# An earlier shared-expert add, two more fixed expert blocks and smaller zero writes in a Mamba and mixture-of-experts kernel

## What was changed

Three things change. In the tail, VectorE's `add_shared(t - 10)` stands ahead of `first_norm(t)` instead of behind it and behind the router. `NFIX` becomes a number of each cut: 18 instead of 16 on the even cores, 16 as before on the odd ones. The zero buffers in HBM shrink from 384 to 128 rows, and the zero rows are written in pieces of 128 rows, one every three steps, instead of one block of `RB` rows every eight steps; on even cores these are 126 pieces instead of 44 blocks, on odd cores 68 instead of 34.

```diff
-    def __init__(self, PK, NK, RB, QT):
+    def __init__(self, PK, NK, RB, NFIX, QT):
...
-FIRST = Cut(0, KCUT, 384, 9)
-SECOND = Cut(KCUT, KALL, 256, 20)
+FIRST = Cut(0, KCUT, 384, 18, 9)
+SECOND = Cut(KCUT, KALL, 256, 16, 20)
...
-ZROWS = max(c.RB for c in (FIRST, SECOND))
+ZROWS = 128
...
-        NCLR = NBLK + NBLK - NFIX
+        NCLR = (NBLK + NBLK - NFIX) * JT
...
-            sy.dma_start(out=zb16.rearrange("(a p) c -> p a c", p=128),
-                         in_=g_b[0][:].rearrange("p (o c) -> p o c", o=1)
-                         .broadcast_to([128, ZROWS // 128, D])).then_inc(s_zt, 16)
+            sy.dma_start(out=zb16, in_=g_b[0][:]).then_inc(s_zt, 16)
...
-                if i < NBLK:
-                    sy.dma_start(out=xs[i * RB:(i + 1) * RB, :], in_=zb16[0:RB, :]).then_inc(s_xz, 16)
+                if i < NBLK * JT:
+                    sy.dma_start(out=xs[i * 128:(i + 1) * 128, :], in_=zb16).then_inc(s_xz, 16)
                 else:
-                    b = NFIX + i - NBLK
-                    sy.dma_start(out=ys[b * RB:(b + 1) * RB, :], in_=zb32[0:RB, :]).then_inc(s_xz, 16)
+                    i += (NFIX - NBLK) * JT
+                    sy.dma_start(out=ys[i * 128:(i + 1) * 128, :], in_=zb32).then_inc(s_xz, 16)
...
-                if k >= 2 and s % 8 == 5 and 8 * (k - 2) + s // 8 < NCLR:
-                    clear_rows(8 * (k - 2) + s // 8)
+                i = (st - 2 * NSTEP) // 3
+                if k >= 2 and st % 3 == 1 and i < NCLR:
+                    clear_rows(i)
...
             for t in range(NT):
+                if t > SHLAG:
+                    add_shared(t - SHLAG - 1)
                 first_norm(t)
...
                     if t == GROUPS[g][-1] + 5:
                         take_ranks(g)
-                if t > SHLAG:
-                    add_shared(t - SHLAG - 1)
             add_shared(NT - SHLAG - 1)
```

More of the change, by code:

```diff
@@ L26 @@
 EPS = 1e-5
-NFIX = 16
 SW = 20
@@ L46 @@
 class Cut:
-    def __init__(self, PK, NK, RB, QT):
-        self.PK, self.NK, self.RB, self.QT = PK, NK, RB, QT
+    def __init__(self, PK, NK, RB, NFIX, QT):
+        self.PK, self.NK, self.RB, self.NFIX, self.QT = PK, NK, RB, NFIX, QT
         self.NT = (NK - PK) * TA // 128
@@ L331, in programs @@
     def programs(cut):
-        PK, NK, NT, RB, NBLK, NTHR = cut.PK, cut.NK, cut.NT, cut.RB, cut.NBLK, cut.NTHR
+        PK, NK, NT, RB, NBLK, NFIX, NTHR = cut.PK, cut.NK, cut.NT, cut.RB, cut.NBLK, cut.NFIX, cut.NTHR
         NQ, NR0, NS = 4 * NK, PK * NSTEP, NK * NSTEP
@@ L718, in sp_front @@
             sy.wait_ge(s_init, 6)
-            sy.dma_start(out=zb16.rearrange("(a p) c -> p a c", p=128),
-                         in_=g_b[0][:].rearrange("p (o c) -> p o c", o=1)
-                         .broadcast_to([128, ZROWS // 128, D])).then_inc(s_zt, 16)
+            sy.dma_start(out=zb16, in_=g_b[0][:]).then_inc(s_zt, 16)
             for h in range(2):
-                sy.dma_start(out=zb32[:, h * 512:(h + 1) * 512].rearrange("(a p) c -> p a c", p=128),
-                             in_=g_b[0][:].bitcast(F32).rearrange("p (o c) -> p o c", o=1)
-                             .broadcast_to([128, ZROWS // 128, 512])).then_inc(s_zt, 16)
+                sy.dma_start(out=zb32[:, h * 512:(h + 1) * 512], in_=g_b[0][:].bitcast(F32)).then_inc(s_zt, 16)
             def clear_rows(i):
                 sy.wait_ge(s_zt, 48)
-                if i < NBLK:
-                    sy.dma_start(out=xs[i * RB:(i + 1) * RB, :], in_=zb16[0:RB, :]).then_inc(s_xz, 16)
-                else:
-                    b = NFIX + i - NBLK
-                    sy.dma_start(out=ys[b * RB:(b + 1) * RB, :], in_=zb32[0:RB, :]).then_inc(s_xz, 16)
+                if i < NBLK * JT:
+                    sy.dma_start(out=xs[i * 128:(i + 1) * 128, :], in_=zb16).then_inc(s_xz, 16)
+                else:
+                    i += (NFIX - NBLK) * JT
+                    sy.dma_start(out=ys[i * 128:(i + 1) * 128, :], in_=zb32).then_inc(s_xz, 16)
             for st in range(NS):
```

## The computation

```python
x_and_res = x @ W_in                      # 1024 -> 2 * 2048
xi = silu(conv4(xi) + conv_b)
BC, delta = xi @ W_xproj, softplus(xi @ W_dt + b_dt)
h = h * exp(d_i * A) + d_i * B_i * u_i    # 16 states for each of 2048 channels, over 4096 positions
y = (sum_n(h * C_i) + xi * D_param) * silu(res)
u = layernorm(x + y @ W_out)
s = softmax(u @ centroids.T + expert_biases)         # 16 experts, the best two
routed = sum over the two experts of gate * (u @ Wr[e].T + br[e])
shared = (sum of two experts u @ Ws[e].T + sum(bs)) / 2
out = layernorm(u + routed + shared)
```

## Where the time went without the edit

| what | before |
|---|---|
| median of three runs | 3759.04 us |
| the profiled execution's own time | 3739.9 us |
| its span on the slowest core (core 6) | 3738.3 us |
| spans of the even cores 0, 2, 4, 6 | 3698.1, 3692.0, 3715.2, 3738.3 us |
| spans of the odd cores 1, 3, 5, 7 | 3592.7, 3601.3, 3569.0, 3585.1 us |
| mean granted TensorE clock, core 6 / core 3 | 0.866 / 0.791 |
| expert tiles evacuated (L1680) on cores 0, 2, 4 / core 6 / odd cores | 51 / 54 / 32 |
| busy share on core 6: PE, DVE, ACT, POOL | 71%, 71%, 46%, 61% |
| core 6, 3000 to 3100 us: PE, DVE, POOL busy, clock | 66.89, 26.37, 0 us, 0.81 |
| core 6, zero writes: `xs` x30 of 768 KB, `ys` x14 of 1536 KB | first issued at 659.1 us, last at 2012.1 us |

### Its profile

One profiled execution on the slowest core, in us unless ns is written; L12 is line 12 of the kernel. 1 busy time (PEld: TensorE's weight loads), 2 busy tenths in 40 slices (PEclk: granted clock), 3 DMA queues, 4 the chain that ended last, 5 costly groups with the idle time before them and its releaser, 6 DMA issues.

```text
span 3738.3 us, 49945 instructions; the slowest of 8 cores (3569.0 to 3738.3 us)
## 1 busy us (share of the span) xinstructions
PE 2655.9 (71%) x12135; PEld 1441.1 (39%) x12186; DVE 2640.3 (71%) x1957; ACT 1737.0 (46%) x4144; POOL 2277.4 (61%) x1269
## 2 busy tenths in 40 slices
PE   5377878787776777768787987878767865569710
PEld 4244534444443344334343543535323322234300
DVE  1288889789786787878988989989995433312236
ACT  2255555555654555546556565665542211012135
POOL 1487878788776777867878988888881000320022
PEclk8698989899888898989898988989988888879865
DMA  8843626658476577588695542514132221279647
GB/s 167 233 122 107 176 55 153 158 144 198 119 161 156 118 171 171 130 176 200 133 243 156 153 119 61 155 51 118 33 119 76 69 68 40 82 277 344 252 177 273
DMA packets 168194, 552.51 MB, mean 148 GB/s; under 512 B 18874, under 2 KB 75802, under 8 KB 149426
## 3 DMA queue, kind: packets, MB, share of 16 engines
q1 hardware_dynamic: 136562, 405.70, 36.2%
q0 software_dynamic: 31328, 143.37, 18.1%
HBM read 522.92 MB, written 182.55 MB: 189 GB/s over the span
## 4 chain that ended last, share of the span: by engine, by line
PE 28%; DVE 27%; issue 18%; DMA 17%; ACT 7%; SPq 1%; POOL 1%; DVEq 1%; ACTq 0%; POOLq 0%
DVE PP L1086 20%; PE PP L835 10%; DMA RA<-wbx 5%; PE PP L790 4%; PE PP L820 4%; PE PP L1360 4%; DMA RA<-wbd 3%; DVE hb L1092 3%; PE PP L1251 3%; ACT PP L950 2%; DMA RA<-W_inx 1%; DMA ys<-r 1%; DMA r<-xs 1%; DMA r<-ys,posi 1%; DMA wbx<-RA 1%
## 5 line engine op out<-in xcount | busy, mean ns | idle before, releaser
L614 POOL TENSOR_TENSOR hb<-du,bcl 128x1020 f32<-128x1020 f32 x704 | 1641.0, 2351 | 343.0 <-PE PP L835 334.7
L835 PE MATMUL PP<-hb,sid 128*128 128x512 f32 x2816 | 1392.7, 632 | 265.1 <-ACT PP L984 127.1
L1086 DVE TENSOR_TENSOR_SCAN PP<-PP,hb 128x1024 f32<-128x1024 f32 x572 | 1308.5, 2288 | 301.9 <-ACT hb L970 195.1
L835 PEld LDWEIGHTS PP<-hb,sid 128*128 128x128 f32 x2816 | 535.1, 205 | 829.2 <-issue 822.0
L950 ACT ACTIVATE PP<-dring,negA 128x1020 f32<-128x1020 f32 x704 | 773.2, 1098 | 0.9
L1092 DVE TENSOR_TENSOR hb<-PP,bcl 128x1024 f32<-128x1024 f32 x572 | 700.8, 1225 | 62.3 <-DVE PP L1086 3.7
L790 PE MATMUL PP<-xb,RA 128*128 128x256 bf16 x2816 | 378.4, 293 | 220.2 <-DMA RA<-wbx 91.3
L963 ACT ACTIVATE carry<-PP 128x4 f32<-128x4 f32 x572 | 98.1, 171 | 771.8 <-DVE hb L1092 771.1
L820 PE MATMUL PP<-xib,RA 128*128 128x256 bf16 x2816 | 359.3, 284 | 133.0 <-DMA RA<-wbd 64.2
L790 PEld LDWEIGHTS PP<-xb,RA 128*128 128x128 bf16 x2816 | 291.6, 105 | 374.4 <-issue 325.9
L523 POOL TENSOR_TENSOR hb<-hb,bcl 128x1024 f32<-128x1024 f32 x132 | 310.5, 2352 | 145.7 <-ACT carry L963 145.5
(11 more groups left out here) (156 smaller groups left out, 1903.8 us busy)
## 6 DMA issues: line engine op xcount, KB each, us to landing
RA<-wbx SPq DMA_DIRECT2D x160, 512.0 KB, 4.9
RA<-wbd SPq DMA_DIRECT2D x80, 1024.0 KB, 7.5
bcl<-bc_hbm SPq DMA_DIRECT2D x176, 256.0 KB, 7.7
wre<-Wre POOLq DMA_DIRECT2D x16, 2048.0 KB, 21.4
ys<-r SPq DMA_DIRECT2D x54, 512.0 KB
xs<-zb SPq DMA_DIRECT2D x30, 768.0 KB, 8.2
ys<-zb SPq DMA_DIRECT2D x14, 1536.0 KB, 14.2
RA<-wbc SPq DMA_DIRECT2D x80, 256.0 KB, 3.9
```

Source lines behind the costliest of these rows:

```text
L614: ge.tensor_tensor(ct3(hb[st % NB][:])[:, :, 1:TA], ct3(du[q % 2][:])[:, :, 1:TA], bcl[n][:, 1:TA].rearrange("p (o t) -> p o t", o=1) .bro ...
L835: mm = te.matmul(YB[:, zb * 512:(zb + 1) * 512], sid128[:], hb[st % NB][:, zb * 512:(zb + 1) * 512], start=False, stop=(n == NST - 1), ski ...
L1086: ve.tensor_tensor_scan(out=hout, data0=dec[b], data1=hb[st % NB][:], initial=0.0, op0=ALU.mult, op1=ALU.add).then_inc(s_scan, 1)
```

## Timing with the edit

Run time went down by 4.1%.

| | before | after |
|---|---|---|
| median | 3757.51 us (4 runs) | 3596.68 us (3588.65 to 3598.58, 4 runs) |
| profiled execution's own time | 3739.9 us | 3598.11 us |
| its span | 3738.3 us (core 6) | 3596.5 us (core 3) |
| ratio | | 0.9588, 95% interval 0.9541 to 0.9635 |

The account below looks back on a forecast made before the run. Core 6 was to fall from 3738 to about 3580 us and core 4 from 3715 to about 3590 us, leaving the ten-tile cores (core 3: 3601 us) as bound, perhaps 5 us less; predicted 3605 us, range 3570 to 3645 us.

Parts of the forecast that it names:

- expert blocks: Expert stage, even cores: eighteen fixed blocks save core 6 about 45 us; seventeen-block cores trade about 40 us for two of 12.8 us.
- zero pieces: Zero-row writes in front of the weight loads: nearly the same bytes in shorter pieces, put at minus 10 us, an estimate.
- three router detours: Layer-norm loop of the twenty-two-tile cores, where a router group lies between tiles: the earlier add saves some 6 us each.
- loop term: Layer-norm loop from tile 10, twenty-two-tile cores: eleven periods save about 8 us each, with the router detours minus 105 us.
- The rival: In-order queue: frequent zero pieces hold up weight loads, 1.3 us per issue, front plus 160 us, time 3760 us; slower 0.01.
- The forecast for the odd cores: Ten-tile cores, loop and block count unchanged: core 3 has 3601 us, with perhaps 5 us from the smaller pieces.

## Review

### Why the prediction was right, and which of its terms were off

The forecast was 3605 us in a range of 3570 to 3645 us; the kernel took 3596.68 us, a ratio of 0.9588 (0.9541 to 0.9635). Even cores are those with twenty-two tiles, odd ones those with ten; of the even ones core 6 needs eighteen expert blocks and the others seventeen.

**The main cause is the place of the shared add.** Moved ahead of the norm and alone, it brought the slowest core from 3740.6 to 3618.7 us, 122 us, where the whole change ended 147 us lower, at 3593.6 us, in runs of another occasion. It took 120 us off the even cores with seventeen blocks; the fixed blocks alone took off 4 us and the zero pieces alone 16 us, together the 140 us that the whole change took off these cores. The shared product of a tile writes the bank pair that the add of the tile before must first empty. That add stood in VectorE's program behind the norm of the current tile, and the norm cannot begin before the current projection is done. So TensorE finished a projection and then stood still for the norm and the add. Two lines of the trace of core 6 before show this order on VectorE: the add that opens the norm (L1498) starts 0.17 us behind the end of the projection, the shared add (L1510) only behind the norm.

```profile
3040.24 1.23 DVE L1498 TENSOR_TENSOR basb<-PP,basb 128x1024 f32<-128x1024 f32 x1 [13.93 <-PE PP L1251]
...
3045.61 1.22 DVE L1510 SCALAR_TENSOR_TENSOR basb<-basb,PP 128x1024 f32<-128x1024 f32 x1
```

The next shared product of TensorE starts at 3047.36 us, after 6.66 us of standing. With the add first, it runs while the projection does. In the trace the period of a tile without a router group fell from 20.5 to 11.9 or 12.6 us, 12.3 us on the mean of four tiles; 12.3 us is what the forecast had added up from the durations of the projection (7.1 us), transpose, scores and the shared product.

**Norm, not router.** With the add placed behind the norm but ahead of the router group, TensorE still stood 6.3 us per tile and the gain was 29 us on the even cores with seventeen blocks instead of 120 us. The forecast had put the three router detours at some 18 us of the total. In the traces four tiles with one detour take 88.8 us before and 81.9 us with the add placed so, which makes 21 us for three; the rest of the 29 us (error 4 us) is not accounted for.

**The clock came back with the wait.** The wait cost more than its length: behind 6.66 us of standing the first seven matmuls took 3.19 us, 456 ns each, which is the lower of the two clock levels (1.2 GHz), and without the wait eight take 1.90 us, the 2.4 GHz level. From the start of a tile's shared product to the next projection core 6 needs 6.1 us before and 4.3 us after, so the lower clock added 1.8 us to the wait of 6.66 us. The granted clock of core 6 over the same 100 us (2960 to 3060 us) rose from 0.81 to 0.99. By the Trainium skill, page "TensorE: Matmul & The Clock Gate", section "HAM oscillation — how this bites in real kernels", a loop in which TensorE waits long enough in every round starts each round's work on the slow clock; the trace of before agrees, with 3.19 us for the first seven matmuls behind each of its twelve waits of 6 to 13 us.

**The loop term was right, and the gain was larger than the loop.** Forecast was minus 105 us. With the add alone, cores 0, 2 and 4 lost 101 us on the mean from the first to the last projection (348 to 247 us), another 7 us up to the last shared product (413 to 305 us in all), and 10 us in the expert blocks (237 to 227 us), which the edit did not touch. These are the spans of one profiled execution each. The blocks of an even core now start some 100 us earlier, at about 3200 us, while its neighbour is at its projections, shared products and scatters and starts its own blocks only at about 3315 to 3335 us. The windows of core 6, before and with the add alone, each within its expert blocks:

```profile
3340.00:3440.00 100.00, 92.16 (x545) 46.87 (x555) 28.07 (x23) 23.98 (x24) 7.50 (x8) 0.98 0.99 341
```

```profile
3240.00:3340.00 100.00, 98.21 (x603) 50.34 (x601) 30.61 (x25) 25.60 (x25) 7.55 (x8) 1.00 1.00 373
```

The DMA engines are busy all the time in both (share 0.99 and 1.00), and move 373 instead of 341 GB/s; core 7 moved 258 GB/s in the first window and 126 GB/s in the second. The Trainium skill, page "HBM Reference", section "Specifications (TRN2)", says that the two cores of an HBM domain share its bandwidth and that a core streaming alone gets more than its share; the two windows agree. That contention is the reason why the blocks became shorter is the likeliest reading, but no run varied it by itself.

**The expert blocks were mis-sized, by the price of a conditional block.** The forecast took 45 us off core 6 and 13 us off the others. Eighteen fixed blocks alone took 31 us off core 6 and 4 us off the others (errors 4 us each), and on top of the early add 34 and 8 us (errors 14 and 5 us). The price of a fixed block, 12.8 us from a stretch of sixteen, held: with the fixed blocks alone core 6 needed 230 us for eighteen. What was too high is what they replace. The forecast took 74 us for the two conditional blocks of core 6, and that stretch ends only at the first gather of the last norm. Between the last expert matmul and that gather lie 11 us, and they lie there with fixed blocks too. The two blocks themselves take 63.6 us, 31.8 us each, and the single one of the other even cores takes 30 to 32 us where the forecast had about 40 us. With these prices the trade is worth 38 us on core 6 and 5 us on the others, as measured within the errors. With the add early as well, eighteen blocks of core 6 take 217 us; that is the shortening of the blocks told above.

**The zero pieces were mis-sized the other way.** Forecast were minus 10 us on the even cores and minus 5 us on the odd ones, called an estimate; alone they brought 16 and 19 us. The rival, that 126 issues at 1.3 us each on one queue hold up the weight loads and cost 160 us, did not come true: an issue took about 0.5 us at the median on core 6, and the kernel became faster. It is the spread that helps: the same pieces issued two or three at a time left the odd cores 7 us below before, spread they left them about 20 us below, and the sum of the waits of an odd core's TensorE for weights between 500 and 2200 us fell from 274 to 244 us with the spread and to 266 us with the bursts.

**What bounds the kernel now.** The forecast said that the ten-tile cores, whose tail the change does not shorten, would set the end near 3600 us. They do: an odd core was the slowest in all four runs of the whole change, and in all four with the early add and the fixed blocks but the large zero writes, at 3610.2 us on the mean. The pieces are therefore worth some 17 us at the end, and the 182 us that core 6 lost on the mean are worth only 147 us.

**Part of the closeness is luck.** The forecast for the odd cores started from the one profiled execution, in which the slowest of them was at 3601 us, and took 5 us off. Over ten executions the slowest odd core was at 3609.3 us on the mean, and the whole change has it at 3593.6 us, 16 us lower. The start was 8 us too low and the gain 11 us too small, so most of the two errors cancelled. The even cores came out some 25 us lower than forecast (core 6 at 3554 us on the mean for 3580 us, core 4 at 3566 us for 3590 us), since the early add brought more than its 105 us; this did not show in the time, because the odd cores hold the end.

### What to carry to other kernels

When two engines hand a few banks back and forth, look at what stands ahead of the instruction that frees a bank in its engine's program, and put the freeing one ahead of whatever must wait for work in flight. Multiply such a wait by its count, and add what TensorE loses behind it on the lower clock (here 1.8 us on 6.66 us). In a program with several kinds of cores, work out the sum for each kind, since the gain ends where the next kind begins, and start it from the mean of several executions of the slowest core of that kind. When a part of the program is to be replaced, price only the stretch that goes, not what follows it in either case. Spread bulk writes that share a queue with loads that someone waits for; here that was worth some 12 us of the 19 us that smaller writes brought.

### What the runs showed that was not expected

While GpSimd issues the 44 scatters of rows, each 0.97 us with 0.30 us between, shared adds on VectorE stood still whose products TensorE had long finished. On core 6 before, TensorE has ended its product by 3251 us, the add starts at 3279.57 us, and the trace puts its idle time to a remote releaser:

```profile
3242.16 1.22 DVE L1510 SCALAR_TENSOR_TENSOR basb<-basb,PP 128x1024 f32<-128x1024 f32 x1 [3.08 <-issue]
3279.57 1.22 DVE L1510 SCALAR_TENSOR_TENSOR basb<-basb,PP 128x1024 f32<-128x1024 f32 x1 [36.19 <-remote]
```

The gaps differ from core to core and hit both kernels: after the change core 2 took 362 us from its first projection to its last shared product where core 0 took 305 us, yet its experts began at 3177 us and those of core 0 at 3193 us, so little of it reached the end. What holds VectorE there was not tried.
